# Attention of a decoder layer: V and ones as weights on four column groups, inverted sums spread by transpositions, logits of four tiles at once

### What is the reference?

```python
Q = (x @ Wq + bq).reshape(2, 1024, 16, 16).transpose(0, 2, 1, 3)
K = (ctx @ Wk + bk).reshape(2, 64, 16, 16).transpose(0, 2, 1, 3)
V = (ctx @ Wv + bv).reshape(2, 64, 16, 16).transpose(0, 2, 1, 3)
attn = softmax(einsum('bhqd,bhkd->bhqk', Q, K) / 4, axis=-1)
out = einsum('bhqk,bhkd->bhqd', attn, V).transpose(0, 2, 1, 3).reshape(2, 1024, 256)
x = layernorm(x + out @ Wo + bo)
...
logits = x.reshape(2048, 256) @ Wr + br        # 8 experts
```

### What does the change do?

The weighted values take V of a pair of heads (128 x 32) as weights and the 512 tokens of PT as the moving operand; the four pairs of a half of the features are written to partitions 0, 32, 64 and 96 of one bank. The sums are products of their own, with a 128 x 32 pattern of ones as weights, for all eight pairs in one bank. Per block the sums are copied, transposed to tokens on partitions, inverted, spread over 16 features each by ScalarE, transposed back, and multiplied with the values by VectorE; what results already has features on partitions, so the transposition of each tile and the split into parts are gone. The output projection is a plain float32 product, with WO loaded without splitting. The logits of four tiles are computed at once with the router's columns, padded to 32, as weights on four column groups, then transposed back one unit later. The diff, cut:

```diff
-    LAG = {"z1": -5, "mx": 2, "nmt": 6, "sc": 7, "pv": 11, "att": 12, "z2": 13, "x2t": 15, "lg": 16}
+    LAG = {"z1": -5, "mx": 2, "nmt": 6, "sc": 7, "nu": 9, "de": 11, "dt": 12, "rt": 12, "at": 13, "z2": 13, "x2t": 15,
+           "lg": 16}
...
-        wr_s = place("wr_s", [P, KC, E], F32)
+        wr_s = place("wr_s", [P, KC, 32], F32)
...
-        WO = [place(n, [P, KC, D], F32R) for n in ("WOH", "WOL")]
+        WO = place("WO", [P, KC, D], F32)
...
-        VB = place("VB", [P, B, PR, 2, DK + 1], F32)
-        ATT = place("ATT", [P, TPB, D], F32)
...
+        head_ones = place("head_ones", [P, KC, 32], F32)
+        ATT = place("ATT", [P, 2, KC, BLK], F32)
+        NUM = place("NUM", [P, KC, BLK], F32)
+        RECX = place("RECX", [P, TPB, KC, P], F32)
...
+        REC = place("REC", [P, TPB, KC, HD // KC], F32)
...
+            sp.dma_start(WO[:], wo.rearrange("(c p) n -> p c n", p=P)).then_inc(wo_in, 16)
...
+            link(pool.memset(wr_s[:, :, E:32], 0.0))
...
+            link(pool.memset(head_ones[:], 0.0))
+            for c in range(KC):
+                link(pool.memset(head_ones[0:SE, c, 2 * c:2 * c + 1], 1.0))
+                last = pool.memset(head_ones[SE:P, c, 2 * c + 1:2 * c + 2], 1.0)
+                if c < KC - 1:
+                    link(last)
+            last.then_inc(vb_init, 1)
...
-            whole(WO, wo_s, wo_in)
...
                 if j == 0 and m >= 2:
-                    wait_filled(act, ("pv", TPB * (m - 1) - 1))
+                    wait_filled(act, ("den", m - 2))
...
+                for stage, c in (("nu", 0), ("de", 1)):
+                    m = block_of(g, stage)
+                    if m is not None:
+                        wait_filled(act, ("num", m, c))
+                        if m:
+                            wait_moved(act, ("rect", m - 1, c))
+                        act.activation(NUM[:, c], bank[7][:], ACT.Copy).then_inc(moved[7], 1)
+                m = block_of(g, "de")
+                if m is not None:
+                    wait_filled(act, ("den", m))
+                    if m:
+                        wait_filled(act, ("rect", m - 1, KC - 1))
+                    act.activation(DEN[:], bank_of(("den", m))[:], ACT.Copy).then_inc(sem_moved(("den", m)), 1)
+                m = block_of(g, "dt")
+                if m is not None:
+                    wait_moved(act, ("dent", m))
+                    act.activation(RECX[:].rearrange("p t c (h d) -> p (t c h) d", d=DK),
+                                   REC[:].rearrange("p t c h -> p (t c h)").unsqueeze(2)
+                                   .to_broadcast([P, TPB * HD, DK]), ACT.Copy).then_inc(rec_spread, 1)
+                n = batch_of(g, 0)
+                if n is not None:
+                    wait_filled(act, ("lg", n))
+                    if n:
+                        wait_filled(act, ("lgt", n - 1))
+                    act.activation(LGT[:], bank_of(("lg", n))[:, 0:P], ACT.Copy).then_inc(sem_moved(("lg", n)), 1)
...
+                    if t >= TPB and t % TPB == 0:
+                        wait_filled(act, ("lg", t // TPB - 1))
+                    act.activation(X2T[:, t % TPB, :], bank_of(("x2t", t))[:, 0:D], ACT.Copy)\
                         .then_inc(sem_moved(("x2t", t)), 1)
...
+            pe.wait_ge(wo_in, 16)
...
-            def weighted(t, half):
-
-                m, s = t // TPB, t % TPB
-                o = turn(("pv", t)) if half == 0 else bank_of(("pv", t))
-                if t == 0 and half == 0:
+            def weighted(m, c):
+                o = turn(("num", m, c))
+                if m == 0 and c == 0:
                     pe.wait_ge(vb_made, 2)
                     wait_moved(pe, ("v", 1))
-                for j in range(4 * half, 4 * half + 4):
+                for q in range(TPB):
+                    wait_moved(pe, ("sc", m, TPB * c + q))
+                for q in range(TPB):
+                    j = TPB * c + q
+                    last = pe.matmul(o[32 * q:32 * q + 32, :], VB[:, m // 2, j].rearrange("p h d -> p (h d)"),
+                                     PT[m % 2][:, j, :], start=True, stop=True)
+                last.then_inc(sem_filled(("num", m, c)), 1)
+
+            def sums(m):
+                o = turn(("den", m))
+                pe.wait_ge(vb_init, 2)
+                for c in range(KC):
+                    for q in range(TPB):
+                        last = pe.matmul(o[32 * q:32 * q + 32, :], head_ones[:, c], PT[m % 2][:, TPB * c + q, :],
+                                         start=(c == 0), stop=(c == KC - 1))
+                last.then_inc(sem_filled(("den", m)), 1)
+
+            def sums_transposed(m):
+                o = turn(("dent", m))
+                wait_moved(pe, ("den", m))
+                for t in range(TPB):
+                    last = pe.transpose(o[:, t * P:(t + 1) * P], DEN[:, t * P:(t + 1) * P], ident[:])
+                last.then_inc(sem_filled(("dent", m)), 1)
+
+            def inverses_spread(m):
+                for c in range(KC):
+                    o = turn(("rect", m, c))
+                    pe.wait_ge(rec_spread, m + 1)
+                    for t in range(TPB):
+                        last = pe.transpose(o[:, t * P:(t + 1) * P], RECX[:, t, c, :], ident[:])
+                    last.then_inc(sem_filled(("rect", m, c)), 1)
+
+            def attention_out(t):
+                m, s = t // TPB, t % TPB
+                o = turn(("z2", t))
+                for c in range(KC):
                     if s == 0:
-                        wait_moved(pe, ("sc", m, j))
-                    last = pe.matmul(o[:, j * 34:(j + 1) * 34], PT[m % 2][:, j, s * P:(s + 1) * P],
-                                     VB[:, m // 2, j].rearrange("p h d -> p (h d)"), start=True, stop=True)
-                if half == 1:
-                    last.then_inc(sem_filled(("pv", t)), 1)
-
-            def attention_transposed(t):
-                wait_moved(pe, ("pv", t))
-                o = turn(("att", t))
-                for c in range(KC):
-                    last = pe.transpose(o[:, c * P:(c + 1) * P], ATT[:, t % TPB, c * P:(c + 1) * P], ident[:])
-                last.then_inc(sem_filled(("att", t)), 1)
-
-            def attention_out(t):
-                o = turn(("z2", t))
-                wait_moved(pe, ("att", t))
-                split_matmuls(o[:, 0:D], [
-                    ((ATH[:, t % 2, c], ATL[:, t % 2, c]), both(WO, ALLP, c, ALLP)) for c in range(KC)
-                ]).then_inc(sem_filled(("z2", t)), 1)
+                        wait_moved(pe, ("rect", m, c))
+                    last = pe.matmul(o[:, 0:D], ATT[:, m % 2, c, s * P:(s + 1) * P], WO[:, c, :],
+                                     start=(c == 0), stop=(c == KC - 1))
+                last.then_inc(sem_filled(("z2", t)), 1)
 
...
-            def logits(t):
-                if t == 0:
+            def logits(n):
+                if n == 0:
                     pe.wait_ge(bias2_in, 16 * (6 + NG))
-                o = turn(("lg", t))
-                wait_moved(pe, ("x2t", t))
-                for c in range(KC):
-                    last = pe.matmul(o[:, 0:E], X2T[:, t % 2, c * P:(c + 1) * P], wr_s[:, c, :],
-                                     start=(c == 0), stop=(c == KC - 1))
-                last.then_inc(sem_filled(("lg", t)), 1)
+                    pe.wait_ge(pool_consts, 1)
+                o = turn(("lg", n))
+                wait_moved(pe, ("x2t", TPB * n + TPB - 1))
+                for c in range(KC):
+                    for s in range(TPB):
+                        last = pe.matmul(o[32 * s:32 * s + 32, 0:P], wr_s[:, c, :], X2T[:, s, c * P:(c + 1) * P],
+                                         start=(c == 0), stop=(c == KC - 1))
+                last.then_inc(sem_filled(("lg", n)), 1)
+
+            def logits_transposed(n):
+                o = turn(("lgt", n))
+                wait_moved(pe, ("lg", n))
+                pe.transpose(o[:, 0:P], LGT[:], ident[:]).then_inc(sem_filled(("lgt", n)), 1)
...
-                    if half == 1 and live(g, "lg"):
-                        logits(g - LAG["lg"])
+                    if half == 1 and batch_of(g, 0) is not None:
+                        logits(batch_of(g, 0))
+                    if half == 1 and batch_of(g, 1) is not None:
+                        logits_transposed(batch_of(g, 1))
...
-                    if live(g, "pv"):
-                        weighted(g - LAG["pv"], half)
+                    if half == 1 and block_of(g, "nu") is not None:
+                        weighted(block_of(g, "nu"), 0)
+                    if half == 0 and block_of(g, "de") is not None:
+                        weighted(block_of(g, "de"), 1)
+                    if half == 1 and block_of(g, "de") is not None:
+                        sums(block_of(g, "de"))
+                    if half == 0 and block_of(g, "dt") is not None:
+                        sums_transposed(block_of(g, "dt"))
...
```

(158 more changed lines are left out.)

### What did one profiled run look like?

One profiled execution on the slowest core, in us unless ns is written; L12 is line 12 of the kernel. 1 busy time (PEld: TensorE's weight loads), 2 busy tenths in 40 slices (PEclk: granted clock), 3 DMA queues, 4 the chain that ended last, 5 costly groups with the idle time before them and its releaser, 6 DMA issues.

```text
span 353.2 us, 4538 instructions
## 1 busy us (share of the span) xinstructions
PE 250.8 (71%) x1419; PEld 197.4 (56%) x1419; DVE 191.8 (54%) x599; ACT 146.5 (41%) x256; POOL 156.0 (44%) x205
## 2 busy tenths in 40 slices
PE   2989999887877899999984001226889979978000
PEld 2845565554544679999973000115679868878000
DVE  2355645848856558665763777811347262562054
ACT  3634255243476554653223423002495581920015
POOL 5593315462642215444121592047811497435523
PEclk9999999999999999999985555555989998989655
DMA  7921000007191808200001999014350255342576
GB/s 210 276 5 32 1 2 2 0 0 173 25 205 23 192 12 192 64 14 3 0 2 57 308 407 331 4 46 109 92 178 2 30 116 121 65 86 32 55 240 240
DMA packets 33404, 34.91 MB, mean 99 GB/s; under 512 B 10980, under 2 KB 25701, under 8 KB 33125
## 3 DMA queue, kind: packets, MB, share of 16 engines
q1 hardware_dynamic: 29956, 30.29, 30.6%
q0 software_dynamic: 3072, 4.26, 7.3%
q10 hardware_dynamic: 352, 0.07, 0.1%
HBM read 18.03 MB, written 8.45 MB: 75 GB/s over the span
## 4 chain that ended last, share of the span: by engine, by line
PE 53%; DVE 15%; ACT 9%; issue 9%; DMA 7%; POOL 4%; another core or an unknown queue 1%; SPq 0%; ACTq 0%; DVEq 0%; POOLq 0%
PE bank L1014 11%; PE bank L1244 8%; DMA summed_rows<-OUT,idx 4%; PE bank L1194 4%; DVE junk L1678 4%; PE bank L1093 4%; PE bank L1381 4%; PE bank L1276 2%; PE bank L1231 2%; PE bank L1177 2%; ACT bank L979 2%; PE bank L1043 2%; PE bank L1165 2%; PE bank L1207 2%; ACT WDH L943 1%
## 5 line engine op out<-in xcount | busy, mean ns | idle before, releaser
L774 POOL DMA_INDIRECT summed_rows<-OUT,idx x16 | 27.7, 1729 | 34.9 <-DVE OUT L1756 20.3
L708 POOL TENSOR_SCALAR var_eps<-mean_var 128x1 f32<-128x1 f32 (+1 forms) x36 | 8.3, 230 | 77.7 <-DVE mean_var L1558 77.3
L1244 PEld LDWEIGHTS bank<-VB,PT 128*128 128x128 f32 x256 | 32.4, 192 | 1.2
L1244 PE MATMUL bank<-VB,PT 128*128 128x34 f32 x256 | 32.0, 270 | 0.0
L1381 PE MATMUL bank<-WDH,MH 128*128 128x256 f32 x80 | 24.4, 305 | 5.3 <-DVE OUT L1756 5.3
L1772 DVE TENSOR_TENSOR ML<-bank,MH 128x512 fp32r<-128x512 f32 x20 | 13.6, 689 | 24.3 <-ACT MH L984 19.8
L1565 DVE TENSOR_REDUCE NMF<-bank 128x8 f32<-128x512 f32 x32 | 21.8, 681 | 7.6 <-PE bank L1207 7.5
L763 POOL DMA_INDIRECT XG<-routed_rows,idx x16 | 15.5, 966 | 23.5 <-DVE idx L1746 19.0
L979 ACT ACTIVATE bank<-bank,b_up_c 128x512 f32<-128x512 f32 (+1 forms) x24 | 15.8, 657 | 20.9 <-PE bank L1014 16.9
L1381 PE MATMUL bank<-WDL,MH 128*128 128x256 f32 x80 | 23.9, 299 | 0.0
L1381 PE MATMUL bank<-WDH,ML 128*128 128x256 f32 x80 | 23.8, 298 | 0.0
(11 more groups left out here) (285 smaller groups left out, 734.2 us busy)
## 6 DMA issues: line engine op xcount, KB each, us to landing
WDR<-in_L_ffn_W_down SPq DMA_DIRECT2D x8, 640.0 KB
QS<-QH SPq DMA_DIRECT2D x32, 128.0 KB, 2.9
WUR<-in_L_ffn_W_up SPq DMA_DIRECT2D x4, 682.0 KB, 5.3
routed_rows<-X SPq DMA_DIRECT2D x2, 1056.0 KB, 10.5
X<-in_x SPq DMA_DIRECT2D x4, 512.0 KB, 5.4
QS<-QL SPq DMA_DIRECT2D x16, 128.0 KB, 2.7
summed_rows<-X SPq DMA_DIRECT2D x2, 1024.0 KB, 9.3
Y<-summed_rows SPq DMA_DIRECT2D x8, 256.0 KB, 4.6
```

The source lines that it names most:

```text
L774: pool.indirect_dma_start(summed, bass.IndirectOffsetOnAxis(ap=idx[:, 2 * e + h:2 * e + h + 1].bitcast(U32), axis=0), OUT[:, (2 * e + h) % ...
L1244: last = pe.matmul(o[:, j * 34:(j + 1) * 34], PT[m % 2][:, j, s * P:(s + 1) * P], VB[:, m // 2, j].rearrange("p h d -> p (h d)"), start=Tr ...
```

### How long did it take before?

| | before |
|---|---|
| time, median of 3 runs | 358.39 us (356.31 to 359.05) |
| profiled execution, its own time | 355.14 us |
| its span | 353.2 us |
| PE busy | 250.8 us (71%) |
| DVE busy | 191.8 us (54%) |
| ACT busy | 146.5 us (41%) |
| POOL busy | 156.0 us (44%) |

### What was predicted before the run?

TensorE was taken as the bound: 51 us of its work replaced by 36 saves 15 us, less 8 us for inverting the sums, with VectorE close behind, leaving about 5 us. Predicted 353 us, range 344 to 366.

### What happened to the run time?

New time over old: 1.0204, so slower.

| | before | after |
|---|---|---|
| time, median of 10 runs each | 358.12 us | 365.57 us |
| profiled execution's span | 353.2 us | 360.6 us |
| PE busy | 250.8 us | 242.0 us |
| ACT busy | 146.5 us | 151.0 us |

The ratio of after to before is 1.0204, with a 95% interval of 1.0171 to 1.0236: slower by about 2%, where 353 us, faster, was forecast.

The account below looks back on a forecast made before the run.

Parts of the forecast that it names:

- the saved work of TensorE that was to become time: Attention, projection and logits: 51 us of TensorE work replaced by 36, 15 us saved if all four column groups overlap.
- the charge for the inversion: Softmax sums, each block: one long chain over ScalarE and VectorE while TensorE waits in order, 2 us a block, 8 in all.
- TensorE is the limit of the attention stage: Where the change acts, 150 to 160 us: TensorE busy all the time at full clock, VectorE 5.7 us in 10.
- four column groups work at once: Weighted values and sums: 64 products of 512 columns cost 13.8 us if four groups overlap, 55 us one after another.
- The rival that I named for a slower kernel: Column groups: a product's two records start in order, 64 products take 28 us, TensorE gains nothing, 363 us; any slower result 0.33.
- The float32 projection: Output projection: two 512-column products a tile at 0.86 us each, 13.8 us, against 11.5 us for six single-record ones.
- the 64 products on column groups: Weighted values and sums: 13.8 us with four groups at once, 23 us by the skill's 2.38 times.
- The logits: Logits of four tiles at once: 7.2% of the 115 us chain before, 2 to 4 us after.
- about 5 us of the gain remain: Whole change: about 5 us kept of TensorE's 15, after the inversion's 8 and with VectorE's work per tile close behind.
- VectorE's work: Attention stage: VectorE's own work per tile then lies close behind as a limit; no size of its own given.

### Why was the prediction wrong?

The main cause of the measured 7.45 us: after the change TensorE, in program order, stands still once per block, four times, 8.9 us in all, while the softmax sums are inverted on VectorE and spread on ScalarE, and runs at about half clock behind two of the four waits. With the inverses feeding nothing and all work kept (the kernel without the wait, below), the kernel took 353.1 us instead of 365.6; with the spread one unit later and the kernel complete, 357.9. Two terms of the forecast failed: the saved work of TensorE that was to become time, 15 us, of which 5.3 us did, and the charge for the inversion, 8 us, which was 12.5. That the kernel without the wait meets the forecast of 353 us is luck.

- **That TensorE is the limit of the attention stage**, full for 10 of 10 us, was right, for the kernel before alone. After the change another limit takes its place: in the kernel without the wait TensorE works 50.4 of the 58.3 us from the fifth score product to the last exponential, and the same stretch took 57.9 us before, with 54.0 us of work. TensorE's work fell there, and the stretch did not get shorter; all that the stage gained lies behind the last exponential, 23.9 us instead of 27.55. TensorE's 7.9 idle us in the first stretch are waits of at most 1.5 us, for the scaled values, the queries and the exponentials among others; no run takes them away one by one, so which of them sets the pace stays open.
- **That four column groups work at once** was right: eight float32 products of 512 columns take 1.72 us, two of full width take the same 1.72 us. The Trainium skill, "TensorE: Matmul & The Clock Gate", Part 3, has 2.38 times for three column tiles; this trace shows up to four times for four (the sums), and 3.2 to 3.5 times where only four products follow each other (the values, 0.99 to 1.07 us). The rival that I named for a slower kernel, that the two records of a product would keep the groups from overlapping, fell, though its time, 363 us, came close.
- **That TensorE loses 15 us of work, and that this becomes time but for the chains**: the step that failed most. From the fifth score to the routing its busy time fell from 77.8 to 66.2 us in the kernel without the wait, 11.5 us, and a part of that is the clock at the end of the stage, 0.84 before and 0.99 there. The float32 projection took 1.06 us a tile in most places, not 0.86, 17.5 us in all where I had 13.8; the 64 products on column groups took 15.5 us where I had 13.8. And of the 11.5 us only 5.3 us became time: 358.4 us, the kernel before in the runs beside this one, less 353.1.
- **The logits** I had at 8.3 us before and 2 to 4 us after, so at about a third of the 15 us. Alone on the kernel before they take the time to 353.4 us, by a ratio of 0.987 (0.979 to 0.995), which is as much as the whole change gives without its wait. So the new attention, whose products were most of the saved work, shows next to no gain of its own: 0.3 us by these medians, 1.3 us by the stage in the two traces. With its wait it ends at 365.6.
- **That the inversion costs 2 us a block, 8 us in all**: it cost 12.5 us, 365.6 less 353.1. The waits alone were 8.9 us, so the chain was nearly sized right. The longest, 3.1 us, has the maxima (1.19 us) and their rounding (0.39 us) ahead of the inversion on VectorE, then the reciprocals (0.57 us) and the spread copy (1.06 us); in the last two blocks, with no maxima ahead of the inversion, it is 2.0 and 1.9 us. The clock I had not thought of: 1.75 us of TensorE work took 3.3 and 3.5 us behind two of the waits, at a granted clock of 0.57 and 0.51, which is 3.3 us more.
- **That about 5 us of the gain remain**: 15 less 8 is 7, and I took off another 2 us for VectorE's work without a number of its own. The kernel without the wait keeps 5.3 us, but by another way: a smaller gain, and no charge. In it TensorE still waited 3.9 us for the scaled values, and at the end each tile takes 2.5 us through the layer norm on VectorE and GpSimd, a chain in which TensorE has no part.

The chain of one tile at the end, in the kernel without the wait (start us, us, what), shows the 2.5 us from one addition to the next:

```profile
180.86 0.34 DVE X L1622
181.22 0.44 DVE bn L1627
182.03 0.23 POOL var_eps L732
182.33 0.58 POOL rstd L733
182.94 0.41 DVE X L1723
183.35 0.34 DVE X L1622
```

The Trainium skill, "TensorEngine Tiling (Array Packing)", PSUM Bottleneck, says that after a 4× speedup of TensorE the "PSUM copy may become bottleneck". The trace agrees in part: reading the banks stands in the chain of the inversion (the sums' copy, 0.60 us, and the reciprocals, 0.57 us a block), but no engine that does it is full, ScalarE being busy for 35.5 and VectorE for 33.1 of the 66.2 us from the fifth score product to the last exponential, and the step that ends the waits is the spread copy, which reads no bank. That copy does not cost by its load: cut from 1.06 us to one element, in the kernel without the wait, it left 353.2 against 353.1 us.

### What carries over to other kernels?

When a change moves work from a full in-order engine to a chain over several others, count the chain's latency at the place where that engine meets it, not only the work; a lag that was enough for the shorter chain before need not be enough for the longer one. One more pipeline unit between the chain and its consumer took the time from 365.6 to 357.9 us here; the unit itself costs up to 4.6 us where the pipeline empties. A wait of TensorE can cost more than its length where the clock falls behind it. And work taken off the limiting engine is worth only what the next limit leaves: 11.5 us of it gave 5.3.

### What did the runs show of the hardware that I had not expected?

- Four column groups of 128x32 float32 weights overlap: 16 records of 512 columns in 1.72 us at best, the time of four full-width records; 8 such records took 0.99 to 1.07 us.
- TensorE's granted clock was 0.57 over the 3.3 us that followed an idle 3.1 us, and 0.51 after an idle 1.9 us, near the level of 1.2 GHz of two; in the kernel without these waits the same instructions ran at 1.00, the level of 2.4 GHz. Behind a wait of 2.0 us, at 164.21 us, the eight transpositions took 1.06 us, so not every such wait was followed by a fall.
